# Attention scores from two fp32r parts on row halves of TensorE, with the maximum pass's band terms accumulated by an identity matmul

## The edit

q and k are split into two fp32r parts (high and low) for the scores; only q keeps its three bf16 parts as well, for the band. A head's stack is now 48 rows (high-high, low-high, high-low) and 2 for the maximum, and two heads share a tile: even heads lie at partitions 0 to 49, odd ones at 64 to 113. Score matmuls of one head and maximum matmuls of the next are issued alternately, a score chunk at a time. VectorE no longer adds the band to `again`: an fp32 matmul with the identity accumulates it in PSUM.

```diff
-        units = [(0, ("q", 0), qs, 0), (1, ("q", 1), qs, 1), (2, (0, 0), kh, 0), ...
+        units = [(0, ("q", 0), qx, 0), (1, ("q", 1), qx, 1), (2, (0, 0), kh, 0), ...
...
+                            sp.dma_start(dst...[here[0], :, here[1]], pair[u % 4][:].bitcast(F32))
+                        for e in range(NQ):
+                            sp.dma_start(qs...[bass.ds(b * E + e * P, P), :, c * CH:(c + 1) * CH], part[m % 4][:])
...
-        q = [sb(f"q{u}", [P, S], BF16) for u in range(HEADS)]
-        k = [[sb(f"k{l}{u}", [P, S], BF16) for u in range(HEADS)] for l in range(2)]
+        q = [sb(f"q{i}", [P, S], F32R) for i in range(HEADS // 2)]
+        k = [[sb(f"k{l}{i}", [P, S], F32R) for i in range(HEADS // 2)] for l in range(2)]
-        band = [sb(f"band{i}", [P, W * 2 * KT], F32) for i in range(2)]
+        band = [sb(f"band{i}", [P, 2, KT, W], F32) for i in range(2)]
+        ident = sb("ident", [P, P], F32)
...
+        def rows_of(stack, u, rows):
+            base = SIDE * (u % 2)
+            return stack[u // 2][base + rows.start:base + rows.stop, :]
...
-            def scores_of(out, a, b, u, kt, rows):
-                for c, d, early in segments(a, b, CH, kt):
-                    mm = nc.tensor.matmul(out[:, c - a:d - a], k[early][u][0:rows, kt * P:(kt + 1) * P],
-                                          q[u][0:rows, c:d], start=True, stop=True)
-                return mm
+            def product(out, a, cut, u, kt, rows, first=True):
+                c, d, early = cut
+                return nc.tensor.matmul(out[:, c - a:d - a], rows_of(k[early], u, rows)[:, kt * P:(kt + 1) * P],
+                                        rows_of(q, u, rows)[:, c:d], start=first, stop=True, skip_group_check=True)
+            def add_chunk_band(chunk, pair, hd):
+                ...
+                return nc.tensor.matmul(again[c][:, q0 - a:q1 - a], ident[:], band_of(pair, hd, kt, w0, w0 + q1 - q0),
+                                        start=False, stop=True, skip_group_check=True)
...
+                        mine, other = segments(sa + c * CH, sa + (c + 1) * CH, CH, skt), segments(a, a + CH, CH, kt)
+                        for i in range(max(len(mine), len(other))):
+                            if i < len(mine):
+                                mm = product(score[(f + 1) % 2], sa, mine[i], su, skt, GUARDED)
+                                if c == 1 and i == len(mine) - 1:
+                                    mm.then_inc(score_rdy, 1)
+                            if i < len(other):
+                                last = product(again[c], a, other[i], nxt, kt, PLAIN, i == 0)
+                        (add_chunk_band((half, kt, c), (u + 1) // 2 % 2, nxt % 2) or last).then_inc(again_rdy, 1)
...
                     for f, st in enumerate(plan):
-                        scores(f + 1, j)
-                        maximum_chunk(f, 0)
+                        score_and_maximum(f, 0)
                         if f:
                             value_products(f - 1)
-                        maximum_chunk(f, 1)
+                        score_and_maximum(f, 1)
                         if st[3]:
                             item_products(f)
...
-                            add_chunk_band(chunks[i], nxt // 2 % 2, nxt % 2, done + 1)
+                            chunk_maximum(chunks[i], done + 1, done - 1, j * 2 * HEADS + 2 * u + half + 1)
                             if c == 0:
                                 add_band(f + 1, j)
-                            added = added_by(i)
-                            chunk_maximum(chunks[i], None if added is None else ..., done - 1, ...)
```

More of the change, by code:

```diff
@@ L63, in project_qkv @@
 def project_qkv(nc, t, scratch):
-    qs, kh, kl, vs = scratch
+    qs, qx, kh, kl, vs = scratch
     with ExitStack() as ctx:
@@ L78, in project_qkv @@
         part = [sb(f"part{i}", [P, 3, CH], BF16) for i in range(4)]
+        pair = [sb(f"pair{i}", [P, 2, CH], F32R) for i in range(4)]
         vst = sb("vst", [P, H, KT, HD], F32)
@@ L85, in project_qkv @@
         f_rdy, p1_rdy, r_rdy, p2_rdy, p3_rdy = (sem(n) for n in ("f_rdy", "p1_rdy", "r_rdy", "p2_rdy", "p3_rdy"))
+        high_rdy, low_rdy = sem("high"), sem("low")
+        pair_out = [sem(f"pair_out{i}") for i in range(4)]
         v_rdy = sem("v_rdy")
@@ L93, in project_qkv @@
         NUB = NU * CPB
+        NQ = 2
+        NQB = NQ * CPB
         def bias_of(key):
             return cols[:, key[1], 0:1] if key[0] == "q" else kbias[:, key[0], key[1]:key[1] + 1]
-        def s_slot(c, s):
-            return (c * NU + s) % 4
         sem.start()
@@ L119, in _ @@
                         for s, (_, _, dst, e) in enumerate(units):
[L121 to L124, removed]
+                            u = c * NU + s
+                            here = bass.ds(b * E + e * P, P), slice(c * CH, (c + 1) * CH)
+                            sp.wait_ge(low_rdy, b * NUB + u + 1 + ONE)
+                            sp.dma_start(dst.rearrange("a r n -> r a n")[here[0], :, here[1]],
+                                         pair[u % 4][:].bitcast(F32)).then_inc(pair_out[u % 4], 16)
+                        for e in range(NQ):
+                            m = c * NQ + e
+                            sp.wait_ge(p3_rdy, b * NQB + m + 1 + ONE)
+                            sp.dma_start(qs.rearrange("a r n -> r a n")[bass.ds(b * E + e * P, P), :, c * CH:(c + 1) * CH],
+                                         part[m % 4][:]).then_inc(part_out[m % 4], 16)
                     sp.wait_ge(v_rdy, b * CPB + CPB + ONE)
@@ L129, in _ @@
                 for i in range(4):
-                    sp.wait_ge(part_out[i], 16 * B * NUB // 4 + ONE)
+                    sp.wait_ge(part_out[i], 16 * B * NQB // 4 + ONE)
+                    sp.wait_ge(pair_out[i], 16 * B * NUB // 4 + ONE)
                 sp.wait_ge(v_out, 16 * B + ONE)
-                for dst in (qs, kh, kl):
+                for dst in (qs, qx, kh, kl):
                     sp.dma_start(dst[:, NH * HD:NHP * HD], dst[:, 0:4 * HD]).then_inc(pad_out, 16)
                 sp.dma_start(vs[NH:NHP], vs[0:4]).then_inc(pad_out, 16)
-                sp.wait_ge(pad_out, 64 + ONE)
+                sp.wait_ge(pad_out, 80 + ONE)
             @block.tensor
@@ L166, in first_part @@
                         act.wait_ge(qk_mm, b * 4 * CPB + 4 * (n // NU) + a + 1 + ONE)
[L168 removed]
+                        act.wait_ge(low_rdy, b * NUB + max(n - 1, 0) + ONE)
                         nc.scalar.activation(full[n % 2][:], acc[a][:], ACT.Identity,
                                              bias=bias_of(key)).then_inc(f_rdy, 1)
[L172 to L174 removed]
+                        if n % NU < NQ:
+                            m = n // NU * NQ + n % NU
+                            act.wait_ge(part_out[m % 4], b * (16 * NQB // 4) + 16 * (m // 4) + ONE)
+                            nc.scalar.activation(part[m % 4][:, 0, :], acc[a][:], ACT.Identity,
+                                                 bias=bias_of(key)).then_inc(p1_rdy, 1)
+                        act.wait_ge(pair_out[n % 4], b * (16 * NUB // 4) + 16 * (n // 4) + ONE)
+                        nc.scalar.activation(pair[n % 4][:, 0, :], acc[a][:], ACT.Identity,
+                                             bias=bias_of(key)).then_inc(high_rdy, 1)
                     def second_part(n):
[L177 to L178 removed]
+                        m = n // NU * NQ + n % NU
+                        act.wait_ge(r_rdy, b * NQB + m + 1 + ONE)
+                        nc.scalar.activation(part[m % 4][:, 1, :], rest[m % 2][:], ACT.Copy).then_inc(p2_rdy, 1)
                     for n in range(NUB):
                         first_part(n)
[L181 removed]
+                        if 0 < n % NU <= NQ:
                             second_part(n - 1)
[L183 removed]
             @block.vector
@@ L194, in remainder @@
                         dve.wait_ge(f_rdy, b * NUB + n + 1 + ONE)
[L195 to L199, removed]
+                        if n % NU < NQ:
+                            m = n // NU * NQ + n % NU
+                            dve.wait_ge(p1_rdy, b * NQB + m + 1 + ONE)
+                            dve.wait_ge(p3_rdy, b * NQB + max(m - 1, 0) + ONE)
+                            nc.vector.tensor_tensor(rest[m % 2][:], full[n % 2][:], part[m % 4][:, 0, :],
+                                                    ALU.subtract).then_inc(r_rdy, 1)
+                        dve.wait_ge(high_rdy, b * NUB + n + 1 + ONE)
+                        nc.vector.tensor_tensor(pair[n % 4][:, 1, :], full[n % 2][:], pair[n % 4][:, 0, :].bitcast(F32),
+                                                ALU.subtract).then_inc(low_rdy, 1)
                     def third_part(n):
-                        dve.wait_ge(p2_rdy, b * NUB + n + 1 + ONE)
-                        dve.wait_ge(r_rdy, b * NUB + n + 1 + ONE)
-                        nc.vector.tensor_tensor(part[n % 4][:, 2, :], rest[n % 2][:], part[n % 4][:, 1, :],
```

(103 more changed lines are left out.)

35 lines of the change are left out of this document (19 added, 16 removed).

## What the kernel has to compute

```python
q, k, v = proj(Wq, bq), proj(Wk, bk), proj(Wv, bv)      # [2, 16, 2048, 16]
idx = jnp.clip(pos[None, :] - pos[:, None], -20, 20) + 20
attn1 = jnp.einsum('bhqd,bhkd->bhqk', q, k)
attn2 = jnp.einsum('bhqd,qkd->bhqk', q, rel_k[idx])
attn = jax.nn.softmax((attn1 + attn2) / 4, axis=-1)
w1 = jnp.einsum('bhqk,bhkd->bhqd', attn, v)
w2 = jnp.einsum('bhqk,qkd->bhqd', attn, rel_v[idx])
out = (w1 + w2).transpose(0, 2, 1, 3).reshape(B, S, E) @ Wo.T + bo
```

## The kernel as it stood

| | before |
|---|---|
| time, median of 3 runs | 4518.95 us (4518.93 to 4521.84) |
| profiled execution: time / span | 4519.64 us / 4517.8 us |
| granted TensorE clock, mean of the span | 0.912 of full speed |
| busy: TensorE / VectorE / ScalarE / GpSimd | 3761.6 / 2956.7 / 2129.2 / 572.0 us |
| HBM read / written | 196.40 / 68.29 MB |
| steps of the attention begun between 400 and 2300 us | 923 (exponentials, L682) |

### Its profile

How to read it: one execution, slowest core, us unless ns; L and a number is a source line. 1 busy time by engine, 2 the same in 40 slices (tenths; PEclk the granted TensorE clock), 3 DMA queues, 4 the chain that set the end, 5 groups by cost and what they waited for, 6 DMA issues and landing times. The chain is left out here.

```text
span 4517.8 us, 91024 instructions
## 1 busy us (share of the span) xinstructions
PE 3761.6 (83%) x30396; PEld 2187.4 (48%) x30396; DVE 2956.7 (65%) x5304; ACT 2129.2 (47%) x3073; POOL 572.0 (13%) x368
## 2 busy tenths in 40 slices
PE   7289999999999999999993669959969996499990
PEld 4134443443444344344441348838744543389990
DVE  6288888888888888888872634452345556347773
ACT  7046666666666666666650222222222232236662
POOL 0411111111111111111110000000000000233335
PEclk9589999999999999999996679989989997699995
DMA  6301111111111111111115010000000000326663
GB/s 221 119 25 28 31 37 28 35 37 28 32 30 37 26 37 37 29 31 31 37 27 159 10 63 28 19 19 1 0 21 0 0 0 0 135 97 225 233 212 119
DMA packets 188618, 257.77 MB, mean 57 GB/s; under 512 B 72169, under 2 KB 147785, under 8 KB 182409
## 3 DMA queue, kind: packets, MB, share of 16 engines
q1 hardware_dynamic: 170781, 173.84, 13.6%
q0 software_dynamic: 17376, 78.13, 5.0%
HBM read 196.40 MB, written 68.29 MB: 59 GB/s over the span
## 5 line engine op out<-in xcount | busy, mean ns | idle before, releaser
L799 DVE TENSOR_TENSOR att_kmax<-att_kmax,again 128x512 f32<-128x512 f32 x1980 | 1322.4, 683 | 172.6 <-PE again L485 157.6
L682 ACT ACTIVATE att_prob<-score 128x1024 f32<-128x1024 f32 x1024 | 1041.2, 1021 | 564.9 <-DVE score L831 397.4
L485 PE MATMUL again<-att_q,att_k 96*128 96x512 bf16 (+3 forms) x2508 | 840.5, 362 | 127.3 <-DVE att_kmax L799 72.9
L572 PE MATMUL oacc<-att_prob,att_v 128*32 128x256 f32 (+1 forms) x8704 | 662.1, 381 | 0.0
L485 PE MATMUL score<-att_q,att_k 128*128 128x512 bf16 (+3 forms) x2434 | 626.7, 352 | 25.6 <-issue 25.0
L485 PEld LDWEIGHTS again<-att_q,att_k 96*128 96x128 bf16 x2508 | 214.7, 97 | 772.5 <-DVE att_kmax L799 567.4
L572 PEld LDWEIGHTS oacc<-att_prob,att_v 128*32 128x32 f32 x8704 | 216.3, 109 | 333.8 <-issue 295.9
L736 POOL PARTITION_ALL_REDUCE att_allmax<-att_kmax x66 | 213.4, 3234 | 1224.6 <-DVE att_kmax L799 1218.7
L781 DVE TENSOR_TENSOR again<-again,att_band 128x147 f32<-128x147 f32 (+2 forms) x726 | 258.7, 356 | 136.8 <-PE again L485 134.6
L485 PEld LDWEIGHTS score<-att_q,att_k 128*128 128x128 bf16 x2434 | 225.8, 101 | 151.0 <-issue 31.2
L491 PE MATMUL item_acc<-att_qband,att_ktab 96*128 96x32 bf16 x2822 | 195.0, 236 | 84.5 <-DMA att_qband<-q_parts 77.6
(11 more groups left out here) (262 smaller groups left out, 6594.5 us busy)
## 6 DMA issues: line engine op xcount, KB each, us to landing
att_qband<-q_parts SPq DMA_DIRECT2D x216, 64.0 KB, 2.1
att_q<-q_parts SPq DMA_DIRECT2D x216, 64.0 KB, 2.2
att_k<-k_late SPq DMA_DIRECT2D x216, 64.0 KB, 2.2
att_k<-k_early SPq DMA_DIRECT2D x216, 64.0 KB, 2.2
slots<-in_blank SPq DMA_DIRECT2D x1, 9984.0 KB, 33.5
moe_xg<-slots SPq DMA_DIRECT2D x39, 256.0 KB, 2.9
results<-moe_y SPq DMA_DIRECT2D x39, 256.0 KB, 2.2
ffn_wb<-router_rows SPq DMA_DIRECT2D x64, 128.0 KB, 3.3
```

The costliest lines, as they stand in the source:

```text
L485: mm = nc.tensor.matmul(out[:, c - a:d - a], k[early][u][0:rows, kt * P:(kt + 1) * P], q[u][0:rows, c:d], start=True, stop=True)
L572: mm = nc.tensor.matmul(oacc[g * VC:(g + 1) * VC, a - g * QG:b - g * QG], v[u % 2][:, early, kt * VC:(kt + 1) * VC], prob[f % NPROB][:, a: ...
L682: nc.scalar.activation(prob[f % NPROB][:], score[f % 2][:], ACT.Exp, scale=0.25).then_inc(exp_done, 1)
L799: nc.vector.tensor_tensor(here, here, again[c][:], ALU.max).then_inc(again_read, 1)
```

## A guess before measuring

The prediction took TensorE and VectorE together to bound the attention's steps, neither resting. From 4519 us it took 174 for the steps and 15 for the first maximum pass, added 10 for the projection: 4340 us, range 4190 to 4500.

## On the chip

Slower: a run takes 10.2% more time than it did.

| | before | after |
|---|---|---|
| time, median | 4520.4 us (4 runs, 4518.93 to 4522.76) | 4988.76 us (4 runs, 4963.26 to 5125.08) |
| ratio, 95% interval | | 1.1017 (1.0974 to 1.1059) |
| profiled execution: time / span | 4519.64 / 4517.8 us | 4984.93 / 4983.1 us |
| granted TensorE clock, mean of the span | 0.912 | 0.817 |
| first exponential starts at | 260.0 us | 326.9 us |

The kernel became 10% slower; the ratio leaves out the slowest run after, 5125.08 us, in which the granted clock (0.783) was lower than in the other three (0.814 to 0.821). The three last lines place the 465 us between the two profiled spans: 67 us ahead of the attention's loop, 398 us in it, 1 us behind it.

A forecast was written before the change was run, and what follows sets the result against it.

The forecast's parts named there:

- score and maximum matmuls on separate row halves: Attention loop, TensorE: the four matmuls of a step hold the array 0.85 us; side by side they give back up to 0.43.
- a step of 2.06 us between 400 and 2300 us: Attention loop before the change: 1900/923 us a step, TensorE busy for 93% of it and VectorE for 84%.
- the step that failed: Attention loop: both engines lose roughly 0.2 us a step, less a little for the score: 0.17 us x 1024 steps = 174 us.
- the identity (0.2 us): Attention loop, TensorE: 726 new fp32 identity matmuls at 0.3 us each, with weight load and change of tiling, 0.2 us a step.
- the later second half of the scores: Attention loop: the score's second half comes later and gives a little of the 0.2 us back, leaving 0.17 us a step.
- 0.25 us a step off VectorE: Attention loop, VectorE: band additions to the maximum scores go, 258.7 us over 726 chunks; 1.49 us a step is left.
- the first maximum pass: Alone before the attention loop: it sheds about 15 us of band additions.
- the projection: Ahead of the attention: it writes 60 bytes where it wrote 36 but has less to split, 10 us more.
- The named way to the other side: Attention loop: halves not side by side, identity matmuls drain the array; TensorE's step grows 0.15 us, about 4650 us; slower: 0.16.

## Review

### Why the prediction was wrong

The forecast was 4340 us; the kernel took 4988.76 us, 10% more than before. The main cause is TensorE's clock. The change's score matmuls use 50 and 48 rows of the array instead of 128 and 96, and with so few rows TensorE stayed at 1.2 GHz for 1020 us of the attention's loop, where it had been there for 56 us. That is 361 of the 465 us. Two runs show that it is the depth: the old bf16 kernel with its score matmuls merely cut to 64 rows lost its clock as well (0.63 instead of 0.98 between 400 and 2300 us, and 5253.81 us), and the changed kernel with the same matmuls at 128 and 96 rows, q being zero in the added ones, got it back (0.99, and 4830.1 us, although its matmuls no longer overlap).

Point by point:

- The prediction let score and maximum matmuls on separate row halves run side by side and put the gain at up to 0.43 us a step. They do run side by side, but the gain is half of that. Two pairs of the changed kernel's timeline, at the upper clock:

```profile
1263.94 0.49 PE L513 MATMUL score<-att_q,att_k 50*128 50x512 f32 x1
1263.94 0.49 PE L513 MATMUL again<-att_q,att_k 48*128 48x512 f32 x1
1264.27 0.48 PE L513 MATMUL score<-att_q,att_k 50*128 50x512 f32 x1
1264.28 0.48 PE L513 MATMUL again<-att_q,att_k 48*128 48x512 f32 x1
```

  The second pair starts 0.33 us after the first. In the kernel before, two matmuls one after the other made room for a third in 0.44 us:

```profile
1271.57 0.60 PE L485 MATMUL score<-att_q,att_k 128*128 128x512 bf16 x2
1272.01 0.38 PE L485 MATMUL again<-att_q,att_k 96*128 96x512 bf16 x1
```

  That is 0.11 us back for each pair, 0.22 us a step. The Trainium skill says in TensorEngine Tiling (Array Packing), Key Properties, that different tiles can execute in parallel; this trace agrees, with starts 0.00 and 0.01 us apart.

- The prediction took a step of 2.06 us between 400 and 2300 us and took 0.17 us off it. This is the step that failed. It kept the clock of the old rows, 0.98, as given, though the change altered how much of the array the matmuls use, and the runs at 64 rows and at full depth show that the clock hangs on it. At the lower clock a step takes 3.16 us, and some 323 of the 1024 steps ran there.

- The same step was wrong at the upper clock too, where a step takes 2.07 us against 2.03 before. Its sum had the array time of the halves, the identity (0.2 us) and a little for the later second half of the scores (it went from roughly 0.2 to 0.17 us), but no term for the type. With bf16, the identity and the new order of issue a step is 0.05 us longer, near that little; with fp32r parts at full depth it is another 0.19 us. Between these two runs the weight load of a score chunk went from 100 to 191 ns. The Trainium skill says in TensorE: Matmul & The Clock Gate, Weight-path perf modes, that the fast weight load is on only for 128 weights of a type that is not FP32; these two means agree if fp32r counts as FP32. That the load alone makes the 0.19 us was not tried.

- The prediction took 0.25 us a step off VectorE and put 0.2 us of identity matmuls on TensorE, which the halves were to more than pay for. With the identity as the only edit VectorE's busy time fell by 0.20 us a step (1424.54/927 against 1601.48/923), and the kernel took 4517.88 us (ratio 0.9994, 0.9984 to 1.0003). Relieving one of two engines that hand buffers to each other by loading the other one did not shorten the step.

- The prediction let the first maximum pass shed 15 us and the projection take 10 us more. The projection took 9 us more. The maximum pass became 15 us longer instead (67.9 us against 53.1): it runs at 0.50 of the clock, and there TensorE, with the identity added, ends last (busy 9.5 us of 10 from 310 to 320 us, VectorE 5.8), where VectorE did before. With the band added by VectorE again and all else kept, it took 58.8 us. Not seen at all was the stretch of memory-to-memory copies between the stages, 41 us longer; it was not taken away in a run. Ahead of the loop the kernel lost 67 us where a gain of 5 was forecast.

- The named way to the other side, 4650 us through halves that do not overlap and identity matmuls that drain the array between tilings, has the right sign, but its mechanism is not the main one: the halves do overlap. Its second half may hold in part. From the first instruction of an identity matmul of 166 columns to the next other matmul it is 0.48 us in the changed kernel at the upper clock, and 0.38 us both with the identity as the only edit and with the change at full depth. So beside row halves each one costs 0.1 us more; whether that is a drain was not tried.

One expectation of the explanation failed as well. One more matmul per step, 128 rows deep and 512 columns, was to bring the clock back; it stayed at 0.77 and the kernel took 5477.98 us. So the depth of the score matmuls lowers the clock, but what else in a step would restore it stays open. So does why it comes back after 40 us behind one pause and after 112 behind another.

### What to carry to other kernels

Packing two shallow matmuls into the two row halves pays only as long as the clock holds: here it gave 0.20 us a step at the upper clock, and a step at the lower clock took 1.1 us more than one at the upper. Padding the same matmuls to 128 and 96 rows, with zeros in q, kept the clock and was 159 us faster than packing them. When an edit lowers the rows in use, price the stage at the lower clock as well, by a stretch of the trace that already runs there, before counting array time. A move of work between two engines that pass buffers back and forth is worth trying alone first: here it was worth nothing.

### What the runs showed of the hardware that was not expected

TensorE can be busy without a gap, 10.00 of 10.00 us, and still be granted 0.50 of its clock, for 40 us in the stretch shown and for 112 us behind most pauses. The Trainium skill says in TensorE: Matmul & The Clock Gate, What's actually happening, that the default state is throttled and activity releases the throttle. The busy time of a profile alone does not tell which level is granted: with the same matmuls cut from 128 and 96 rows to 64, TensorE was busy for 98% of the time between 400 and 2300 us, against 93%, and the clock fell from 0.98 to 0.63. Nor did it take useful work: with the change at full depth, where at least half of q's rows were zeros, the clock was 0.99.

Between passes through the loop TensorE pauses. In the changed kernel six of these pauses last 2.0 to 2.5 us, and behind them the clock was low for 40 us once and for 112 us five times. With the old matmuls (pauses of 2.9 to 4.6 us) or with the changed ones at full depth (2.3 to 2.7 us) the same pauses are followed by 3 to 14 us at the lower clock.
